# Self attentions of a two-layer perceiver: a block list's products placed among the second chunk's projections, and identity products of the fixed masks cut to the columns that hold entries

## What was changed

Two things change. First, the function with the block list's products is split in three. In L0a the key projections of chunk 1 stand between the first products and the second (`positions`), and the query projections of chunk 1 between the second and the third (`blocks`). These eight projections are taken out of the list that is dealt out behind the score steps. L1a has no block list and its order stays. Second, a new function gives the columns on which a mask product is made. For L0a it is the diagonal block of 128 columns alone. For L1a the first part keeps its 160 or 192 columns, and the second and third parts at the two edges get 32 columns in place of 160. The number of products stays the same. The products behind them keep their width and their `start=False`; columns that no mask product touched are now first written by the score product.

```diff
+    def bias_columns(self, kb):
+        if self.fixed == 0:
+            return [(kb * P, kb * P + P)]
+        columns = [self.queries_of[kb]]
+        if kb in (0, KT_ - 1):
+            columns += [(0, WINDOW) if kb == 0 else (T - WINDOW, T)] * (BIAS_PARTS[1] - 1)
+        return columns
...
-        def tensor(pe):
+        def counts(pe):
...
+        @staticmethod
+        def positions(pe):
+            t = nc.tensor
             pe.wait_ge(steps_done, 9)
             t.matmul(m.bank[2][0:NB, 0:1], m.upto[0:NB, 0:NB], F, start=True, stop=True).then_inc(products_done, 1)
+
+        @staticmethod
+        def blocks(pe):
+            t = nc.tensor
             pe.wait_ge(steps_done, 11)
...
-        beside_last = [(x, c, d) for c in range(1, DC) for x in "kq" for d in range(DC)] + values_list
+        beside_last = [(x, c, d) for c in range(2 if U else 1, DC) for x in "kq" for d in range(DC)] + values_list
...
                 all_queries(0)
                 if U:
-                    U.tensor(pe)
+                    U.counts(pe)
+                    all_keys(0, [1])
+                    U.positions(pe)
+                    all_queries(1)
+                    U.blocks(pe)
                     pe.wait_ge(U.listed, U.listed_at)
...
                 if not dyn:
-                    parts = BIAS_PARTS[L.fixed] if kt[k] in (0, KT_ - 1) else 1
-                    biases = [m.MBF[j][:, kt[k], q0:q1] for j in range(parts)]
+                    biases = L.bias_columns(kt[k])
...
-                    for j, b in enumerate(biases):
-                        t.matmul(out(g), m.IDB[:, :], b, start=j == 0, stop=False)
+                    for j, (a, b) in enumerate(biases):
+                        t.matmul(out(g, a, b), m.IDB[:, :], m.MBF[j][:, kt[k], a:b], start=j == 0, stop=False,
+                                 skip_group_check=True)
```

More of the change, by code:

```diff
@@ L1531, in scores, with out @@
                 if not dyn:
-                    parts = BIAS_PARTS[L.fixed] if kt[k] in (0, KT_ - 1) else 1
-                    biases = [m.MBF[j][:, kt[k], q0:q1] for j in range(parts)]
-                def out(g):
-                    return m.pair[(2 * s + g // 2) % 3][:, g % 2, q0:q1]
+                    biases = L.bias_columns(kt[k])
+                def out(g, a=q0, b=q1):
+                    return m.pair[(2 * s + g // 2) % 3][:, g % 2, a:b]
                 for g in range(G if biases else 0):
@@ L1546, in products @@
                             pe.wait_ge(exp_ready, i * (2 * NS) + max(0, 2 * s - 2 + g // 2) + B)
-                        t.matmul(out(g), m.KF[rows(g), c, ks], m.QF[rows(g), c, q0:q1], start=not begun, stop=False)
+                        t.matmul(out(g), m.KF[rows(g), c, ks], m.QF[rows(g), c, q0:q1], start=not begun, stop=False,
+                                 skip_group_check=not dyn)
                 if not L.row_mask:
@@ L1561, in scores @@
                 for g in range(G):
-                    last = t.matmul(out(g), stationary[rows(g, NROW), :], m.SHIFT[rows(g, NROW), c, q0:q1], start=False, stop=True)
+                    last = t.matmul(out(g), stationary[rows(g, NROW), :], m.SHIFT[rows(g, NROW), c, q0:q1], start=False, stop=True,
+                                    skip_group_check=not dyn)
                     if g % 2:
```

## What the kernel has to compute

```python
# L0a: 16 heads of 32, 512 positions
scores = jnp.einsum('bhid,bhjd->bhij', q, k) * attn_scale
scores = jnp.where(j >= i, scores, -jnp.inf)
attn = jax.nn.softmax(scores, axis=-1)
# L1a
off = jnp.arange(-K // 2, K // 2)[None, :]          # K = 64
routes = jnp.clip(idx + off, 0, S - 1)              # the same edge key several times
scores = jnp.einsum('bshd,bskhd->bshk', q, k[:, routes]) / np.sqrt(D)
attn = jax.nn.softmax(scores, axis=-1)
```

## The kernel as it stood

| | before |
|---|---|
| median of the timed runs | 1670.54 us |
| the profiled execution's own time | 1666.94 us |
| its span in the profile | 1665.1 us |
| TensorE busy | 1569.9 us (94%) |
| VectorE busy | 1025.1 us (62%) |
| ScalarE busy | 523.1 us (31%) |
| GpSimd busy | 170.3 us (10%) |
| mean granted TensorE clock | 0.974 |

### One profiled run, no edit

The page is one execution under the profiler, slowest core; times in us unless marked ns, Lnnn a source line. Parts: engine busy times, 40 slices in busy tenths (PEclk is TensorE's granted clock), DMA queues, the critical chain, the costliest instruction groups (busy, mean ns, idle before and its releaser), DMA issues. The chain is left out here.

```text
span 1665.1 us, 27852 instructions
## 1 busy us (share of the span) xinstructions
PE 1569.9 (94%) x9262; PEld 750.2 (45%) x9263; DVE 1025.1 (62%) x1708; ACT 523.1 (31%) x781; POOL 170.3 (10%) x126
## 2 busy tenths in 40 slices
PE   7999999999899889999999899999999899989997
PEld 3233332222343377666775433332223244477775
DVE  6778897999756541111112699998989846652223
ACT  2534545778313310000011111115668413200000
POOL 0521021000002010000002222111100001020002
PEclk9999998999999989999999999998999999989999
DMA  5433432220088967777761432212321021249996
GB/s 171 154 112 144 164 139 97 62 55 25 0 150 127 221 237 262 250 242 246 259 230 48 138 125 76 90 38 110 88 76 38 1 89 33 102 161 332 325 332 224
DMA packets 74461, 240.29 MB, mean 144 GB/s; under 512 B 7600, under 2 KB 21824, under 8 KB 55072
## 3 DMA queue, kind: packets, MB, share of 16 engines
q1 hardware_dynamic: 64752, 220.42, 41.2%
q10 hardware_dynamic: 7088, 10.69, 1.8%
q0 software_dynamic: 2560, 8.39, 1.5%
HBM read 214.04 MB, written 35.91 MB: 150 GB/s over the span
## 5 line engine op out<-in xcount | busy, mean ns | idle before, releaser
L1616 ACT ACTIVATE BIG<-banks 128x1024 f32<-128x1024 f32 (+5 forms) x320 | 282.1, 934 | 116.5 <-PE banks L1562 115.7
L1128 DVE CUSTOM_DVE_ANT_0 BIG<-banks,MASK,MX 128x512 bf16<-128x512 f32 (+5 forms) x384 | 229.1, 656 | 65.7 <-issue 37.2
L2182 PE MATMUL banks<-KF,BIG 128*128 128x160 f32 (+1 forms) x1792 | 229.0, 289 | 1.9 <-DVE KF L1879 1.9
L2182 PEld LDWEIGHTS banks<-KF,BIG 128*128 128x128 f32 x1792 | 226.9, 191 | 8.8 <-issue 8.8
L711 PE MATMUL banks<-KF,XN 32*128 32x512 f32 (+4 forms) x1280 | 188.5, 607 | 11.4 <-DVE MX L1128 3.3
L2152 PE MATMUL banks<-BIG,PB 128*128 128x512 f32 x448 | 198.0, 595 | 0.0
L1547 PE MATMUL banks<-XN,KF 32*128 32x512 f32 (+4 forms) x1280 | 185.2, 614 | 6.1 <-ACT BIG L1616 4.0
L1667 DVE TENSOR_TENSOR PB<-PB,BIG 128x2048 f32<-128x2048 f32 (+5 forms) x78 | 165.6, 2123 | 21.2 <-ACT BIG L1616 19.0
L1119 DVE TENSOR_REDUCE MXW<-banks 128x2 f32<-128x1024 f32 x128 | 149.4, 1217 | 29.2 <-PE banks L711 29.1
L1513 PE MATMUL banks<-BIG,V 128*32 128x512 f32 (+4 forms) x1280 | 159.8, 570 | 4.2 <-ACT BIG L1616 2.5
L2152 PEld LDWEIGHTS banks<-BIG,PB 128*128 128x128 f32 x448 | 83.0, 190 | 100.4 <-issue 100.4
(11 more groups left out here) (298 smaller groups left out, 1483.6 us busy)
## 6 DMA issues: line engine op xcount, KB each, us to landing
BIG<-in_L0f_w SPq DMA_DIRECT2D x64, 1024.0 KB, 4.8
BIG<-in_L1f_w SPq DMA_DIRECT2D x48, 1024.0 KB, 5.4
BIG<-in_mask_q SPq DMA_DIRECT2D x16, 1024.0 KB, 9.3
k_saved<-KF SPq DMA_DIRECT2D x32, 256.0 KB, 2.7
CT<-in_ctx SPq DMA_DIRECT2D x6, 1024.0 KB, 4.7
XNT<-in_ctx SPq DMA_DIRECT2D x6, 1024.0 KB, 5.8
v_saved<-V SPq DMA_DIRECT2D x24, 256.0 KB, 2.4
KF<-k_saved SPq DMA_DIRECT2D x24, 256.0 KB, 3.4
```

The source lines that it names most:

```text
L1128: last = v.tensor_tensor_reduce(m.JUNK[:, 2 * half + e, k0:k1], pair[:, e, k0:k1], bias, 1.0, mx, ALU.add, ALU.max, mx)
L1616: a.activation(m.PE_[:, s % NP, 2 * half:2 * half + 2, q0:q1], m.pair[(2 * s + half) % 3][:, :, q0:q1], ACT.Exp).then_inc(exp_ready, 1)
L2182: last = t.matmul(out, W1[k][:, d, f * P:(f + 1) * P], XE[:, d, :], start=d == 0, stop=d == DC - 1)
```

## On the chip

Change in run time: -0.44%.

| | before | after |
|---|---|---|
| median, 20 timed runs each | 1670.55 us | 1661.93 us |
| lowest to highest | 1663.11 to 1677.5 us | 1656.17 to 1671.36 us |
| ratio, 95% interval | | 0.9956 [0.9945, 0.9968] |
| the profiled execution's own time | 1666.94 us | 1656.17 us |
| span in the profile | 1665.1 us | 1654.3 us |

The change is worth 0.44% (0.32 to 0.55%), some 7 us. The medians alone are 8.6 us apart; the ratio goes by all runs and has the interval, so it is the figure to argue from. The profiled execution of the change is the fastest of its twenty, so the two spans (10.8 us apart) flatter it; 3.3 us of that lie ahead of L0a, which starts at 459.5 us in one trace and at 456.2 us in the other, where no instruction was changed.

What follows compares the result with a forecast made beforehand. The prediction took TensorE to bound both places where the change acts. Its terms, 2.1 + 1.6 + 3.3 + 2.3 = 9.3 us, were rounded down to 8.9 for small waits, giving about 1661.6 us, range 1657.5 to 1666.5 us.

Steps and rivals of the forecast that it cites:

- The covered waits: Block list: chunk 1's projections cover TensorE's waits of 1.55 and 0.56 us for VectorE, 0.26 us stays; 2.1 us off.
- The clock: Stretch at the block list, granted clock 0.90 of 17 us: with gaps closed it should not fall, 1.6 us off.
- The later maxima: Score steps: VectorE has slack enough to take their maxima later; no time counted for it.
- L1a's edge products: L1a, TensorE busy 10.00 of 10.00 us: 64 products shrink from 160 to 32 columns; 2.3 us counted of 3.4 us.
- L0a's narrow products: L0a's mask products shed 12,288 columns, 5.1 us; part becomes wait for ScalarE, 3.3 us counted.
- The forecast's own case against itself: Strongest way to a slower kernel, 1675 us: lost gains in L0a's second pass, early weight use, late maxima; slower 0.03.
- waits for ScalarE: L0a's second pass: the gains turn into waits for ScalarE; part of the 1675 us case.
- weights that come late: Shorter passes bring the expert weights' use ahead of their transfers; part of the 1675 us case.
- held-up maxima: Scores starting some 8 us later hold up the maxima by more than the gaps gave; part of the 1675 us case.

## Afterwards

### Why the prediction was right, and where one term was not

The forecast was 1661.6 us and the measured median 1661.93 us. The medians are 8.6 us apart; the ratio of 0.9956 [0.9945, 0.9968] is 7.3 us with 5.3 to 9.2 us as its interval. The forecast was a sum of 9.3 us, of which it took 8.9: 2.1 us for two covered waits at the block list, 1.6 us for the clock behind them, 3.3 us for L0a's narrow mask products and 2.3 us for L1a's. Three of the four terms held, one fell, and its loss was small enough to stay within the range.

**The main cause of the gain** is that TensorE stopped idling at the block list and kept its clock there, which took 3.4 us off the first pass (61.2 to 57.8 us), and that L1a's mask products got shorter, which took 2.8 us off that second pass (29.0 to 26.2 us). With the list's new order alone the kernel ran at 0.9981 [0.9965, 0.9997] of the time before, and with L1a's short products alone at 0.9981 [0.9966, 0.9997], so each is worth some 3 us. With L0a's narrow products alone it ran at 1.0007 [0.9991, 1.0024], no gain that can be told from nothing. (The three parts add up to 0.31% off, the whole change has 0.44%; with intervals of some 0.16% to either side of each, that difference can't be resolved.)

**The covered waits, forecast 2.1 us: right, slightly high.** The waits of 1.55 and 0.56 us are gone from the trace, and the third of 0.26 us stayed, as foreseen. Between the old order with its waits filled by useless products (59.6 us from the first projection to the first mask product) and the new order (57.8 us) lie 1.8 us; that is what covering the waits was worth once the clock was kept.

**The clock, forecast 1.6 us: right, and shown by itself.** Before, the first scores behind the list took 2.09 us, after it 1.14 us for the same eight instructions, and the granted clock of the first pass went from 0.97 to 1.00. With useless products put into TensorE's waits and nothing else changed, the scores also took 1.14 us, that stretch took 59.6 us for 61.2 to 62.9 us, and the kernel ran at 0.9974 [0.9954, 0.9994] of the time before. The low level here is 1.2 GHz, half of the upper 2.4 GHz. The Trainium skill says on its page "TensorE: Matmul & The Clock Gate", section "What's actually happening", that the low clock is the default state and activity lifts it. The trace agrees with it: the same scores took 2.09 us behind idle waits and 1.14 us behind filled ones. The gain is 1.6 us at the least; where the clock stayed low longer, in two other profiles of the old order, it was up to 3.3 us.

**The later maxima cost nothing: right.** The forecast said that VectorE has slack enough to take the rows' maxima later. Its work on them starts 3.9 us later within the pass (10.5 us before, 14.4 us after), and the pass is still 3.4 us shorter, the full sum of 1.8 us of waits and 1.6 us of clock.

**L1a's edge products, forecast 2.3 us: right, slightly low.** Its second pass went from 29.0 to 26.2 us, 2.8 us. Sixty-four products were cut from 160 to 32 columns. In the trace a group of three (one of 160 columns and two at issue) came every 0.21 us before and comes every 0.13 us now; 32 such groups give 2.6 us. If the long product takes 160 columns at 0.42 ns, which is 67 ns, then a short one takes some 31 ns by this estimate, more than its 32 columns' 13 ns. So a short product does not follow the rate down, as the forecast said. The Trainium skill has, on the same page, section "Wait — 56ns, not 53.3ns?", a floor of about 25 ns from start to start however few the columns. The estimate of 31 ns lies above that floor, which fits it but does not measure it. That weights are loaded for each product, the reason that the forecast gave, was not tested.

**L0a's narrow products, forecast 3.3 us: wrong, and this is the step that failed.** The forecast said that 5.1 us of columns are shed, that some of it becomes wait for ScalarE, and that 3.3 us land. On ScalarE it was even too careful: a chunk's period fell from 9.43 to 8.36 us, 4.3 us for four, and the wait for ScalarE grew only from 0.40 to 0.61 us. But of these 4.3 us next to none reached the end of the pass. It took 40.8 and 40.5 us for 40.6 us before; over all profiles with the fill as it was, wide products took 40.4 to 42.5 us (four profiles) and narrow ones 40.5 to 41.4 us (three profiles). TensorE ran sooner into a place in the program, in the third chunk, where it waited 2.5 to 3.1 us for nothing that the profile records. With wide products the same place holds 0.9 to 1.1 us, or no recorded gap. What the forecast had wrong is the path: it took TensorE's own work and ScalarE for all that bounds this pass. In two of three profiles with narrow products TensorE also ran at half clock behind that gap.

What it waited for was tied to the fill of y_slots with zeros, a transfer of 5 MB in 2 KB pieces that held the DMA engines fully for the whole pass. When the fill was moved behind the pass, both long gaps vanished and the pass took 33.9 us with narrow products and 38.2 us with wide ones: the 4.3 us are there as soon as the fill is not. When the fill kept its place but was read in 32 KB pieces, it took 20.5 us for 45.6 us, and the pass again took 33.9 us with narrow and 38.2 us with wide products. That the fill causes the gaps is thus shown. That the thing delayed is the transfer of TensorE's instructions is inferred, from three signs. The gap stands at the same instruction in all kernels, and no engine's work ends there. In the five kernels that have it, TensorE goes on 1.2 to 1.4 us after a 16 KB packet of instructions has landed, 25.0 to 26.6 us into the pass. And with the fill moved or in long pieces the same packet, the second of 16 KB in the pass, lands 14.6 to 18.7 us into the pass, about 5 us or more before TensorE comes to the place, and there is no gap. No run varied the instruction transfers themselves, and the trace doesn't say whose instructions a packet holds.

**The forecast's own case against itself** named waits for ScalarE, weights that come late, and held-up maxima. None came true to any size that tells (ScalarE's waits grew by 0.2 us a chunk, and the maxima were in time); what took L0a's gain was not on the list, although the trace of before has a DMA share of 1.01 in that stretch.

**Why the total still came out within 0.4 us: in good part luck.** By stages the profiles show 3.4 us of the first pass, nothing of L0a's second pass and 2.8 us of L1a's, 6.2 us together, where the forecast took 8.9. Without the term that failed it would have said some 1664.9 us, which is also within its range. The ratio gives 7.3 us, the medians happen to lie 8.6 us apart, and single runs of one kernel scatter over 14 us, so a hit within 0.4 us says nothing about the terms.

### What to carry to other kernels

Before counting work taken off the busiest engine as time, look at the DMA share of that stretch. Here the share was 1.0 with a bulk transfer running, and TensorE, with less work to do, arrived too early at a place in straight-line code, before its next instructions as it seems. The work shed came back as an "issue" gap: 4.3 us of it gave next to nothing until the transfer was moved or cut into fewer pieces, and then it gave all of it. Fill TensorE's short waits with work that is due anyway: here it paid twice, 1.8 us for the waits and 1.6 us or more for the clock behind them.

### What the runs showed of the hardware beyond that

- A transfer from one DRAM tensor to another that repeats a 2 KB row of zeros over 5 MB took 45.6 us, with the engines' share at 1.0 and 115 GB/s written (5120 KB in 45.6 us). With a 32 KB row it took 20.5 us. Both fills together went from over 90 us of saturated DMA to some 40 us, and the whole program, with the change in it, from 1661.9 to 1652.3 and 1654.7 us (measured twice).
- Adding three products that compute nothing used made the kernel faster, 1664.17 us against 1669.02 us, ratio 0.9974 [0.9954, 0.9994], since the clock did not fall behind a wait of 1.55 us.
- A wait at one place can cost more than its length: behind the 2.81 us gap eight score products took 1.93 us for 1.14 us, and the granted clock from 536.5 to 545.4 us was 0.81. Behind a gap of 2.53 us at the same place in another profile the clock stayed at 1.00.
- In five profiles TensorE went on 1.2 to 1.4 us after the second 16 KB packet of instructions of the pass had landed; beside the fill in 2 KB pieces that packet landed (seven profiles) 23.0 to 26.6 us into the pass, without it or with 32 KB pieces 14.6 to 18.7 us.
